# Softmax loop of a graph network: 128 of 3,968 gathered rows of a chunk fetched by SyncE one row at a time, addressed from registers

### Which function is being tuned?

```python
def _L1_gnn_ref(features, W_lin, b_lin, W_out, b_out, src, dst):
    ef = jnp.concatenate([features[src], features[dst]], axis=-1)
    att = jax.nn.relu(ef @ W_lin.T + b_lin)
    mx = jax.ops.segment_max(att, dst, num_segments=n_nodes)
    ex = jnp.exp(att - mx[dst])
    den = jax.ops.segment_sum(ex, dst, num_segments=n_nodes)
    alpha = ex / den[dst]
    new_features = jax.ops.segment_sum(alpha * ef, dst, num_segments=n_nodes)
    return new_features @ W_out.T + b_out

...
h = jnp.maximum(_layernorm(x, axis=-1), 0.0)
x = x + _L0_gnn_ref(h, edge_attr_128, edge_attr_64, src, dst, W1, b1, W2, b2, W3, b3)
h = jnp.maximum(_layernorm(x, axis=-1), 0.0)
x = x + _L1_gnn_ref(h, W_lin, b_lin, W_out, b_out, src, dst)
```

### What does the change do?

The last of a chunk's 31 gathers is taken from GpSimd. In its place SyncE reads the 128 indices of that tile from SBUF into registers, eight at a time, and starts one transfer of one row of 512 bytes for each, its address in `tab2` worked out from the register. The host lays out these indices once more as `in_src_tail`, chunk by partition, and ScalarE loads them at the start. TensorE now waits for both kinds of arrival. The load of `vin` and the store of `rows2` move from SyncE to ScalarE. SyncE still stores `mx`, that of chunk k - 2 behind the fetch of chunk k. The lines of the diff that only hand the new argument on are cut.

```diff
@@ -55,6 +55,7 @@
 K2 = 31
 CHUNKS2 = T // K2
 G2 = 3
+ROWS_AT_ONCE = 8
 BLOCKS = 4
 CB = C // BLOCKS
 EPS = 1e-5
@@ -196,6 +197,7 @@
         def _(act):
             act.dma_start(m.w1_raw[:, :], d.W1).then_inc(s.w_in, 16)
             act.dma_start(m.sources[:, :], d.src_rows).then_inc(s.sources_in, 16)
+            act.dma_start(m.row_sources[:, :], d.src_tail).then_inc(s.row_sources_in, 16)
             for h in range(2):
                 act.dma_start(m.b1_raw[h * C:(h + 1) * C, :], d.b1.rearrange("(c o) -> c o", o=1)).then_inc(s.w_in, 16)
             act.dma_start(m.b23_f[:, 0:C], d.b2.unsqueeze(0).to_broadcast([3, C])).then_inc(s.w_in, 16)
@@ -877,14 +879,15 @@
 
         @block.sync
         def _(sp):
-            def load_b(k):
-                if k:
-                    sp.wait_ge(s.vct_ready, k)
-                sp.dma_start(vin[:, :, :], v_rows[:, k * K2:(k + 1) * K2, :]).then_inc(s.v_in, 16)
-
-            def store_sums(k):
-                sp.wait_ge(s.rows2_ready, k + 1)
-                sp.dma_start(s2_rows[:, k * K2:(k + 1) * K2, :], rows[:, :, :]).then_inc(s.rows2_stored, 16)
+            def fetch_rows(k):
+                if k >= G2:
+                    sp.wait_ge(s.q_ready, BLOCKS * (k - G2 + 1))
+                for p0 in range(0, P, ROWS_AT_ONCE):
+                    _, nodes = nc.values_load_multi_w_load_instructions(
+                        m.row_sources[k:k + 1, p0:p0 + ROWS_AT_ONCE], engines=[mybir.EngineType.SP], min_val=0, max_val=NODES_PAD - 1,
+                        skip_runtime_bounds_check_because="an index of an edge is below the number of nodes")
+                    for p, node in enumerate(nodes, p0):
+                        sp.dma_start(g[k % G2][p:p + 1, K2 - 1, :], d.tab2[bass.ds(node, 1), :]).then_inc(s.fetched_in[k % G2], 16)
 
             def store_max(k):
                 sp.wait_ge(s.mx_ready, BLOCKS * (k + 1))
@@ -892,15 +895,12 @@
 
             sp.dma_start(wb[0:C, :], d.wlin_t[C:2 * C, 0:C]).then_inc(s.wb_in, 16)
             sp.dma_start(wb[C:C + 1, :], d.b_lin[0:C].unsqueeze(0)).then_inc(s.wb_in, 16)
-            load_b(0)
-            load_b(1)
-            for k in range(CHUNKS2):
-                if k + 2 < CHUNKS2:
-                    load_b(k + 2)
-                if k:
-                    store_sums(k - 1)
-                store_max(k)
-            store_sums(CHUNKS2 - 1)
+            sp.wait_ge(s.row_sources_in, 16)
+            for k in range(CHUNKS2 + 2):
+                if k < CHUNKS2:
+                    fetch_rows(k)
+                if k >= 2:
+                    store_max(k - 2)
             sp.wait_ge(s.rows2_stored, 16 * CHUNKS2)
             for q in range(2):
                 sp.wait_ge(s.mx_stored[q], 16 * CHUNKS2 // 2)
@@ -913,7 +913,7 @@
             for k in range(CHUNKS2):
                 if k >= G2:
                     pool.wait_ge(s.q_ready, BLOCKS * (k - G2 + 1))
-                for t in range(K2):
+                for t in range(K2 - 1):
                     nc.gpsimd.indirect_dma_start(g[k % G2][:, t, :], None, d.tab2,
                                                  bass.IndirectOffsetOnAxis(m.sources[:, k * K2 + t:k * K2 + t + 1], 0)).then_inc(s.gather2_in[k % G2], 16)
             pool.wait_ge(s.first_found, 1)
@@ -933,6 +933,9 @@
                 nc.scalar.copy(mask_ps[k % 2][:, :, 1:], same).then_inc(s.mask2_ready, 1)
                 nc.scalar.copy(mask[k % 2][:, :, 1:], same).then_inc(s.mask2_ready, 1)
 
+            def load_b(k):
+                act.dma_start(vin[:, :, :], v_rows[:, k * K2:(k + 1) * K2, :]).then_inc(s.v_in, 16)
+
             def turn_b(k):
 
                 act.wait_ge(s.v_in, 16 * (k + 1))
@@ -940,6 +943,9 @@
                     act.wait_ge(s.z2_ready, BLOCKS * (k - 1))
                     act.wait_ge(s.b_carry, k)
                 nc.scalar.copy(b_run[k % 2][:, :, 1:], vin[:, :, :].rearrange("p t c -> p c t")).then_inc(s.vct_ready, 1)
+                if k + 1 < CHUNKS2:
+                    act.wait_ge(s.vct_ready, k + 1)
+                    load_b(k + 1)
 
             def weights(k, b):
                 n, step, share = k * BLOCKS + b, wt[b % 2], pw[b % 2]
@@ -964,9 +970,11 @@
                 act.wait_ge(s.den_copied, k + 1)
                 act.wait_ge(s.num_copied, k + 1)
                 act.sem_inc(s.rows2_ready, 1)
+                act.dma_start(s2_rows[:, k * K2:(k + 1) * K2, :], rows[:, :, :]).then_inc(s.rows2_stored, 16)
 
             act.wait_ge(s.mask2_zero, 4)
             act.wait_ge(s.carries_zero, 1)
+            load_b(0)
             spread_mask(0)
             turn_b(0)
             turn_b(1)
@@ -1136,7 +1144,8 @@
                     pe.wait_ge(s.arg_ready, n - 1)
                 nc.tensor.matmul(out[:, :, 1:], m.ident[:, :], b_run[k % 2][:, c, 1:], start=True, stop=False, skip_group_check=True)
                 nc.tensor.matmul(out[:, :, 0:1], m.ident[:, :], mx[1 - k % 2][:, c, K2:K1], start=False, stop=False, skip_group_check=True)
-                pe.wait_ge(s.gather2_in[k % G2], 16 * K2 * (k // G2 + 1))
+                pe.wait_ge(s.gather2_in[k % G2], 16 * (K2 - 1) * (k // G2 + 1))
+                pe.wait_ge(s.fetched_in[k % G2], 16 * P * (k // G2 + 1))
                 nc.tensor.matmul(out[:, :, 1:], m.ident[:, :], g[k % G2][:, :, c].rearrange("p t c -> p c t"),
                                  start=False, stop=True, skip_group_check=True).then_inc(s.z2_ready, 1)
 
@@ -1424,6 +1433,8 @@
         self.end_dve = sem("end_dve")
         self.w23_zero = sem("w23_zero")
         self.sources_in = sem("sources_in")
+        self.row_sources_in = sem("row_sources_in")
+        self.fetched_in = [sem(f"fetched_in{q}") for q in range(G2)]
         self.iota_ready = sem("iota_ready")
         self.prepare_dve = sem("prepare_dve")
         self.prepared = sem("prepared")
@@ -1501,6 +1513,7 @@
         self.column_i = sb("column_i", [P, K2 + 1], i32)
         self.max_base_i = sb("max_base_i", [P, 1], i32)
         self.sources = sb("sources", [P, T], i32)
+        self.row_sources = sb("row_sources", [CHUNKS2, P], i32)
         self.bo = sb("bo", [P, C])
         self.fix = sb("fix", [P, 3, C])
         self.link = sb("link", [P, 1])
@@ -1575,6 +1588,7 @@
     arrays = {
         "in_x": padded(x, NODES_PAD),
         "in_src": padded(src, EDGES_PAD),
+        "in_src_tail": np.ascontiguousarray(padded(src, EDGES_PAD).reshape(P, CHUNKS2, K2)[:, :, K2 - 1].T),
         "in_dst_ext": np.concatenate([before.reshape(P, T)[:, :1], dst_pad.reshape(P, T), after.reshape(P, T)[:, -1:]], axis=1),
         "in_dst_rows": dst_pad.reshape(ROWS, ROW),
         "in_rbf_t": np.concatenate([part.transpose(3, 2, 1, 0).reshape(RBF, -1) for part in by_half(edge_attr_128)], axis=1),
```

More of the change, by code:

```diff
@@ L1445, with __init__ @@
 class Dram:
-    def __init__(self, nc, x, src, dst_ext, dst_rows, rbf_t, ef_t, W1, b1, W2, b2, W3, b3, wlin_t, b_lin, wout_t, b_out, out):
+    def __init__(self, nc, x, src, src_tail, dst_ext, dst_rows, rbf_t, ef_t, W1, b1, W2, b2, W3, b3, wlin_t, b_lin, wout_t, b_out, out):
         self.x = x
         self.src_rows = src.rearrange("(p t) -> p t", t=T)
+        self.src_tail = src_tail
         self.dst_ext = dst_ext
@@ L1538, in __init__, with gnn_kernel @@
         self.search_node = sb("search_node", [P, WB])
-def gnn_kernel(nc, x, src, dst_ext, dst_rows, rbf_t, ef_t, W1, b1, W2, b2, W3, b3, wlin_t, b_lin, wout_t,
+def gnn_kernel(nc, x, src, src_tail, dst_ext, dst_rows, rbf_t, ef_t, W1, b1, W2, b2, W3, b3, wlin_t, b_lin, wout_t,
                b_out, out):
-    d = Dram(nc, x, src, dst_ext, dst_rows, rbf_t, ef_t, W1, b1, W2, b2, W3, b3, wlin_t, b_lin, wout_t, b_out, out)
+    d = Dram(nc, x, src, src_tail, dst_ext, dst_rows, rbf_t, ef_t, W1, b1, W2, b2, W3, b3, wlin_t, b_lin, wout_t, b_out, out)
     with ExitStack() as ctx:
```

### Where does the old version spend its time?

The page is one execution under the profiler, slowest core; times in us unless marked ns, Lnnn a source line. Parts: engine busy times, 40 slices in busy tenths (PEclk is TensorE's granted clock), DMA queues, the critical chain, the costliest instruction groups (busy, mean ns, idle before and its releaser), DMA issues. The chain is left out here.

```text
span 4346.1 us, 26382 instructions
## 1 busy us (share of the span) xinstructions
PE 2258.5 (52%) x6989; PEld 1195.2 (27%) x6989; DVE 2711.7 (62%) x4102; ACT 1530.3 (35%) x1827; POOL 3206.2 (74%) x3384
## 2 busy tenths in 40 slices
PE   3777767677766767665713333333333333333335
PEld 2344433343433334333601111111111111111115
DVE  5445454544545544444537777877777777778777
ACT  2222222222222222222224444554445544445442
POOL 5777777777777777776767777777777777777764
PEclk8656566655666665656556665666656666666666
DMA  5454454454554454543124444444444444444432
GB/s 182 152 176 152 145 176 152 146 175 144 162 166 152 151 169 152 168 153 110 55 88 156 148 155 166 166 157 152 151 166 166 157 156 147 166 166 160 154 120 101
DMA packets 179028, 656.01 MB, mean 151 GB/s; under 512 B 62384, under 2 KB 62764, under 8 KB 157503
## 3 DMA queue, kind: packets, MB, share of 16 engines
q1 hardware_dynamic: 70081, 487.19, 31.2%
q0 software_dynamic: 108048, 166.21, 14.9%
q10 hardware_dynamic: 750, 0.91, 0.1%
HBM read 380.21 MB, written 273.87 MB: 150 GB/s over the span
## 5 line engine op out<-in xcount | busy, mean ns | idle before, releaser
L406 POOL DMA_INDIRECT h_src<-h_tab,sources x1612 | 1528.9, 948 | 518.2 <-issue 480.9
L917 POOL DMA_INDIRECT ah_src<-tab,sources x1612 | 1523.5, 945 | 491.3 <-issue 491.3
L1140 PE MATMUL zb_ps<-ah_src,ident 128*128 128x496 f32 x416 | 403.6, 1061 | 1078.5 <-DMA ah_src<-tab,sources 1078.5
L435 PE MATMUL hw<-w_twice,soft 128*128 128x128 f32 x1612 | 523.4, 423 | 601.0 <-DVE msg L591 601.0
L569 DVE TENSOR_SCALAR zc<-z,b1h 128x512 f32<-128x512 f32 x248 | 161.3, 650 | 848.7 <-PE z L420 847.1
L435 PEld LDWEIGHTS hw<-w_twice,soft 128*128 128x128 f32 x1612 | 380.2, 291 | 968.4 <-issue 943.2
L478 ACT ACTIVATE lg<-zc 128x512 f32<-128x512 f32 x248 | 136.5, 550 | 1244.7 <-DVE zc L569 1243.8
L1047 DVE TENSOR_TENSOR_SCAN mx<-mask,zb_ps 128x512 f32<-128x512 f32 x208 | 253.4, 1218 | 468.3 <-PE zb_ps L1140 452.9
L947 ACT ACTIVATE wt<-wt 128x496 f32<-128x496 f32 x208 | 128.7, 619 | 1014.1 <-DVE wt L1050 1014.0
L437 PE MATMUL hw<-w_twice,edge 128*128 128x128 f32 x1612 | 467.6, 389 | 0.0
L1137 PE MATMUL zb_ps<-b_run,ident 128*128 128x496 f32 x416 | 306.1, 828 | 239.8 <-DVE pw_ps L1051 232.0
(11 more groups left out here) (223 smaller groups left out, 3336.7 us busy)
## 6 DMA issues: line engine op xcount, KB each, us to landing
rbf<-in_rbf_t SPq DMA_DIRECT2D x62, 1664.0 KB, 9.5
s<-rows SPq DMA_DIRECT2D x52, 1984.0 KB, 6.9
maxima<-mx SPq DMA_DIRECT2D x52, 1024.0 KB, 4.3
edge<-in_ef_t SPq DMA_DIRECT2D x62, 832.0 KB
v<-zeros SPq DMA_DIRECT2D x62, 832.0 KB
s<-rows SPq DMA_DIRECT2D x62, 832.0 KB, 4.5
vin<-v SPq DMA_DIRECT2D x52, 992.0 KB, 5.0
h_src<-h_tab,sources POOLq DMA_INDIRECT x1612
```

What stands on the lines that cost most here:

```text
L406: nc.gpsimd.indirect_dma_start(g[k % 2][:, t, :], None, d.h1_tab, bass.IndirectOffsetOnAxis(m.sources[:, edge_at:edge_at + 1], 0)).then_in ...
L435: nc.tensor.matmul(out[:, at:at + P], soft[k % 2][:, col:col + P], m.w2_twice[:, :], start=(r == 0), stop=False, skip_group_check=True)
L917: nc.gpsimd.indirect_dma_start(g[k % G2][:, t, :], None, d.tab2, bass.IndirectOffsetOnAxis(m.sources[:, k * K2 + t:k * K2 + t + 1], 0)).th ...
L1140: nc.tensor.matmul(out[:, :, 1:], m.ident[:, :], g[k % G2][:, :, c].rearrange("p t c -> p c t"), start=False, stop=True, skip_group_check= ...
```

### How long did it take before?

| what | before |
|---|---|
| median of 3 runs | 4350.72 us (4348.48 to 4352.07) |
| the profiled execution's own time | 4347.92 us |
| span of its trace | 4346.1 us |
| granted TensorE clock, mean over the span | 0.626 of full speed |
| busy: GpSimd | 3206.2 us (74%) |
| busy: VectorE | 2711.7 us (62%) |
| busy: TensorE matmuls | 2258.5 us (52%) |
| busy: ScalarE | 1530.3 us (35%) |

### Did it help?

The kernel now needs 38.1% more time.

| what | before | after |
|---|---|---|
| median | 4351.40 us (4 runs, 4348.48 to 4352.21) | 6007.27 us (4 runs, 6004.06 to 6008.84) |
| ratio after/before | | 1.3806, 95% interval 1.3782 to 1.383 |
| span of the profiled execution | 4346.1 us | 6006.2 us |
| granted TensorE clock, mean | 0.626 | 0.591 |

The account below looks back on a forecast made before the run. The prediction took SyncE's serial row issues and register work to bound the loop: 2332 us outside it plus 52 chunks of 76.8 us gave 6326 us, stated as 6320 us, between 4950 and 7900 us.

Parts of the forecast that it names:

- The gathers set the pace, and one less is worth 65 us: Softmax loop: 31 gathers at 1.25 us set the 38.8 us chunk; 30 take 37.5 us, giving back 65 us over 52 chunks.
- SyncE's issues alone, at 0.38 us a row, are over the pace of before: SyncE's 128 single-row issues a chunk, at 0.38 us each, take 48.6 us, more than the earlier 38.8 us.
- The arithmetic alone would need about 32.5 us a chunk: Softmax loop: judged by VectorE's last scan of a chunk, arithmetic without the gathers would need about 32.5 us.
- 0.22 us a row for register work: SyncE's register loads and address arithmetic, estimated without a measured price at 0.22 us a row, making 0.60 us a row.
- The sum: Whole kernel: 2332 us outside the loop plus 52 chunks of 76.8 us, at 0.60 us a row, gives 6326 us.
- The two moved transfers don't reach the path: The two transfers ScalarE now begins cost it under 1 us a chunk, for which it has room.
- The store of the maxima behind the fetch adds a delay to each chunk but not to SyncE's pace: SyncE's store of the maxima, queued behind the row fetch, delays each chunk but leaves SyncE's pace alone; no size given.
- The strongest way to the other side: SyncE's row costs under 0.293 us, GpSimd's 37.5 us sets the pace, time 4286 us; chance of faster 0.09.

### Why was the prediction right, and where its sizes were off?

The main cause is SyncE's sequencer. It does 128 issues, 16 register loads and the register arithmetic of a chunk one after another, and that takes 70.8 us where GpSimd needs 37.5 us for the other 30 tiles. The kernel before takes 4351 us. With all rows fetched by SyncE it takes 6007 us, with 64 of the 128 rows 4303 us, and with none 4292 us. The chunk of 70.8 us can be put together from kernels that leave a part of the work out, each difference divided by 52 chunks. The two kernels that leave work out ran once each. They ran on two chips, between which the kernel before differed by 7 us, 0.1 us a chunk.

| part of a chunk | us | from |
|---|---|---|
| 128 issues and the store of the maxima | 44.0 | trace of the kernel with fixed addresses (4608.02 us) |
| 16 loads of eight registers, with 16 products and moves | 13.8 | with all loads, but only the first of eight rows addressed from its register: 5326.75 - 4608.02 us |
| the other 112 products and moves | 13.1 | the changed kernel: 6007.27 - 5326.75 us |
| sum | 70.9 | |

The 44.0 us are not all issues. Rows at fixed addresses come 0.294 us apart where nothing disturbs them, 38.0 us a chunk with the store of the maxima. The rest are stalls of SyncE right behind the start of large transfers: summed over 29 chunks of that trace, its issues take 3.9 us a chunk beyond their median in the 7 us behind ScalarE's store of `rows2`, and 1.4 us behind its own store of the maxima. In the changed kernel the same sums are 2.5 and 0.7 us, 3.2 us of the 70.8 us (38 chunks).

Point by point:

- "The gathers set the pace, and one less is worth 65 us": right. With 30 gathers and no single rows the time fell by 64 us, with a chunk of 37.5 us.
- "SyncE's issues alone, at 0.38 us a row, are over the pace of before": the outcome is right, the reason in part luck. Rows at fixed addresses took 0.34 us each on average, 44.0 us a chunk with the store, and 4608 us in all. The 0.38 us were read from transfers of many rows, whose issue takes 0.33 us. That of one row takes 0.227 us behind a register move and 0.25 us with a fixed address, 0.29 us from one to the next, and at that the issues would be just under the 38.8 us of before. What lifts them over it are the stalls, which the prediction did not have. The mis-sized term, 0.04 us x 128 = 5 us a chunk, is most of the miss of 6 us.
- "The arithmetic alone would need about 32.5 us a chunk": the trace has 32.1 us (3099.60 to 3131.68 us). It changes nothing, as the loop stays above it.
- "0.22 us a row for register work", an estimate that no row priced: it measured (13.8 + 13.1)/128 = 0.21 us. The halves are the loads and the arithmetic.
- The sum: 0.60 us a row and 6326 us were forecast; 70.8/128 = 0.55 us and 6007 us were measured. The time lies in the range of 4950 to 7900 us.
- "The two moved transfers don't reach the path": right for ScalarE, since the kernel without the single rows has the whole gain of the gather. For SyncE it does not hold as it stands: SyncE sets the pace, and behind each store of `rows2` it loses 2.5 us. Whether it would lose them too if it began that store itself was not tested; behind its own store of the maxima it loses 0.7 us.
- "The store of the maxima behind the fetch adds a delay to each chunk but not to SyncE's pace": off in a small term. Begun by SyncE it is a part of its series; begun by ScalarE it gave 9 us in all, within the uncertainty. The delay that it adds to VectorE is not on the path: the trace put 2037.8 us of VectorE's waits down to it, and with the store moved 2070.3 us of them stood as waits for TensorE.
- "The strongest way to the other side: an issue under 0.27 us and loads that overlap". The first half came true (0.227 us) and was not enough: without any registers the rows still came 0.34 us apart on average. The undisturbed 0.29 us are at the edge of the 0.293 us that this way needs. The second half did not come true: 16 loads cost 13.8 us a chunk.

The Trainium skill bears on the loads: "Runtime: NRT & Kernel Launch", section "Instruction fetch mechanics", has a register load from HBM at about 200 ns for each register even in bulk. In this case's trace a load of eight registers from SBUF took 0.79 us, 0.1 us each: a cost of the same kind at half the size, and the measured one counts here. By the Trainium skill's "DMA: Bandwidth & Descriptors", section "Why a DMA increments its semaphore by 16 and not by 1", software can split a contiguous transfer of one dimension so that it is spread over the 16 engines. That did not happen here: the queue of SyncE had 68,417 packets with all rows and 61,761 with half of them, 6,656 fewer for 3,328 rows. These are two packets a row, by their sizes in the trace one of 512 bytes and one of 4, so a row's data is not spread.

```profile
q1 hardware_dynamic: 68417, 332.16, 15.8%
```

```profile
q1 hardware_dynamic: 61761, 330.44, 22.2%
```

These are the lines of that queue (packets, MB, share of 16 engines) with all rows and with half of them. The data engines (the 16 that move the bytes) are not short of time: their busy share was 0.47 in a chunk of the kernel before (3099.60 to 3138.42 us) and 0.26 in one of the changed kernel (4001.31 to 4072.07 us).

### What carries over to other kernels?

Price a transfer by how often its queue can begin one, not by its bytes. Here one indirect transfer of GpSimd brought 128 rows in 1.25 us, 0.01 us a row, while SyncE needed 0.34 us a row with fixed addresses and 0.55 us with addresses from registers. Each against the kernel before on its own chip, 64 rows a chunk cost 18 us over none in all, and 128 rows 1720 us, since past the pace of GpSimd every row counts in full. Look at an average spacing for stalls before calling it the price of an issue: here 0.34 us was 0.29 us and two stretches of slow issues a chunk. Where a trace puts a wait down to a transfer, ask whether another input is just as late before moving it.

### What did the runs show of the hardware that was not expected?

- SyncE's instructions take longer right behind large transfers that ScalarE begins. In the changed kernel, ScalarE's store of `rows2` (2 MB) and SyncE's load of registers that follows it:

```profile
4057.06 0.33 ACTq L973 DMA_DIRECT2D s<-rows  x1
```

```profile
L886 SPq TENSOR_LOAD <-row_sources x1: 2336/2336/2336, 4058.1 to 4058.1; - x1
```

  A load otherwise takes 0.79 us. The next three stores of `rows2` had a load of 2.28 to 2.36 us 1.5 to 2.1 us behind each. It is not one instruction alone: with fixed addresses the six issues that begin 0.8 to 5.6 us behind the store at 3001.35 us took 0.52 to 1.17 us each, and 20 issues 8.6 us and more behind it took 0.252 us:

```profile
L886 SPq DMA_DIRECT2D ah_src<-tab x6: 518/967/1165, 3002.1 to 3007.0; - x6
...
L886 SPq DMA_DIRECT2D ah_src<-tab x20: 252/252/253, 3010.0 to 3015.5; - x20
```

  Behind SyncE's own store of the maxima a load takes 1.32 us in the changed kernel, and two issues take about 1 us each with fixed addresses; with that store begun by ScalarE (at 3351.38 us), an issue of SyncE's just behind it took 0.90 us. In all, these stalls are 3.2 us a chunk with all rows, 3.8 us with half of them (2.9 us behind the store of `rows2`, 0.9 us behind that of the maxima) and 5.3 us with fixed addresses, and with the 0.4 us of the store's issue they are most of the 5 us a chunk that does not go with the rows. They coincide in time with the large transfers; what holds SyncE was not tested.
- A load of eight registers takes 0.79 us and costs 0.86 us of SyncE's time with one product and move, and a product with a move, 37 and 29 ns by themselves, costs 0.117 us a row, as it also adds spaces between instructions: of the 0.41 us from row to row, the issue, the product and the move are 0.29 us. The differences behind the 0.86 and 0.117 us hold a small error, since the stalls are not of one size in the kernels compared.
- Addresses are worked out once for each loaded register: eight registers used 128 times needed 8 products, not 128.
